# Other tokens' routers inside the loop, a shared bank for the experts' sum, and a new stage order

## The chip, the cores and the metric

The kernel runs on the 8 cores of one Trainium2 chip, one batch row of 256 tokens per core. The time is device microseconds of the slowest core, as a median of runs. The names of the engines in the profile: PE is TensorE, PEld its weight loads, DVE VectorE, ACT ScalarE, POOL GpSimd, SP SyncE (which only issues DMAs here).

## What is computed

```python
x  = L0_attn_x                              # (8, 256, 256): batch, tokens, hidden
xn = _layernorm(x)
s  = attention(xn)                          # 16 key heads, 32 value heads of 128
g  = silu(ffn(xn))
x  = x + s * g

# attention: qkv, z, b, a = xn @ weights; causal convolution of 4 taps over the tokens; silu;
# q, k normalized; then for every value head, over the tokens t:
state = state * d_t;  delta = (v_t - k_t @ state) * beta_t
state = state + outer(k_t, delta);  o_t = q_t @ state
y = o * silu(z);  y = y * rsqrt(mean(y * y) + 1e-6) * norm_w;  out = y @ W_out.T

# ffn: 8 experts, top 2, the router over all tokens
logits = gelu(xn @ rw1) @ rw2;  probs = softmax(logits);  wgt, idx = top_k(probs, 2)
for e in range(8):
    Ye = gelu(xn @ w1[e] + b1[e]) @ w2[e] + b2[e]
    Ce = gelu(b1[e]) @ w2[e] + b2[e]
    for k in range(2):
        mask = idx[..., k] == e
        active = any(mask)                  # over all 8 x 256 tokens
        out = out + active * wgt[..., k:k+1] * where(mask, Ye, Ce)
```

`active` is the one quantity that a core can't tell from its own tokens: an expert counts as soon as any token of any core has chosen it. So each core also runs the norm, the router and the top-2 choice of the seven other batch rows.

## The kernel before, in words

Each core holds its 256 tokens as two tiles of 128. All products with weights are made of three fp16 products: the fp32 weights are cast to a high half on their way in (a DMA that casts, issued by GpSimd) and loaded raw as well (issued by SyncE), and GpSimd subtracts the two to get the low half (`low_half`, L65). Activations are split by ScalarE (high half) and VectorE (low half).

There are two parts, with a barrier between them. The first, `prologue`, does the own norm and transposes, the decays (a chain between ScalarE and VectorE), the own router, the routers of the seven others (`transposes`, `router`, `logits` on TensorE, `xT_hi` and `router_hidden` on ScalarE, `other_normed` and `xT_lo` on VectorE), the two choices (`probabilities`, `softmax`, `choose`, `counts`, steps that wait for each other on one semaphore), and the low halves of the first head's and the first expert's weights.

The second, `main_phase`, is a software pipeline over 16 items. Item j is key head j (with its two value heads) and half an expert, j of 16. Every engine runs its own list of stages, `step`, once per step s; `at_lag(l, stage)` runs the stage for item s - l, if there is one. The lists are written out by hand, and an engine works through its list strictly in order, so a stage that waits holds everything behind it in the queue. Where stages hand data over they use semaphores; `ready` waits for item j, `spare` for the item that used the buffer before.

Stages that matter here: on GpSimd `head_hi` (L812 and L817) and `expert_hi` (L803) issue the casting DMAs, `head_lo` and `expert_lo` subtract, four parts each, `unit` and `rms` are the powers -0.5 of the two norms, `y_unit` (L895) scales the output before TensorE transposes it in `y_T` (L1597). On TensorE, `hidden` (L1404) and `product` (L1418) are the two layers of the half expert, `level_P` and `level_X` grow the inverse of a triangular matrix in seven levels, with a copy by ScalarE (`grow`) and a mask by VectorE between them. PSUM has eight banks: b_P, b_X (two), b_s, one for the experts' sum (`expert_ps`), and three shared ones. Which use of a shared bank follows which is a table, `used_before`, and `take` waits for the readers of the use before.

## Time and profile before

| | before |
|---|---|
| median of 3 runs, us | 506.68 (505.83 to 507.85) |
| the profiled execution's own time, us | 509.74 |
| its span on the slowest core, us | 507.9 (cores: 494.5 to 507.9) |
| granted TensorE clock on that core | 0.937 of full speed |
| busy, us: TensorE, VectorE, ScalarE, GpSimd | 392.3, 349.1, 332.3, 329.1 |
| read from HBM, MB | 74.07 |

The page names each group of instructions by its line and by what it writes and reads. Its column "idle before" is the time in which the engine had nothing to do just ahead of such an instruction, with what ended it. Matmuls overlap, so a busy share of TensorE near 100% is not its peak. The distance between the profiled execution's time and its span is 1.8 us.

### The profile page before, as it was taken

What the parts mean: (1) busy time and instruction counts of PE and PEld (TensorE: products, weight loads), DVE (VectorE), ACT (ScalarE), POOL (GpSimd) and SP (SyncE); (2) the same over time, 40 slices, a digit from 0 to 9 for tenths busy, and PEclk for the clock granted to TensorE, in tenths of its full rate; (3) what the DMA queues carried; (4) which work ended last, traced back from release to release, by engine and by line L of the source; (5) the groups of instructions that cost most, each with busy time, mean ns of one, the idle gap of its engine ahead of it and who ended that gap; (6) DMA issues with size and microseconds to landing.
All of it is one profiled execution on the core that took longest, in us unless ns stands there. A gap on an engine that the chain in (4) does not pass through costs nothing.

```text
span 507.9 us, 11886 instructions; the slowest of 8 cores (494.5 to 507.9 us)
## 1 busy us (share of the span) xinstructions
PE 392.3 (77%) x4170; PEld 330.4 (65%) x4170; DVE 349.1 (69%) x910; ACT 332.3 (65%) x851; POOL 329.1 (65%) x329
## 2 busy tenths in 40 slices
PE   3035908296998989898788898988889699998874
PEld 1024706174776778787677786877768588886752
DVE  3167373466698859587758486978778669988444
ACT  1052306175888869697768596978779678986752
POOL 3027104549687787879687787797979589935321
PEclk9999957788999989899989798999999989998997
DMA  8960007593667636463837264637373935000000
GB/s 176 254 162 1 1 0 150 183 185 109 168 181 158 175 108 148 134 163 101 176 106 172 89 148 133 152 111 172 110 177 90 176 101 95 1 3 1 1 1 21
DMA packets 16905, 58.34 MB, mean 115 GB/s; under 512 B 1832, under 2 KB 6480, under 8 KB 12752
## 3 DMA queue, kind: packets, MB, share of 16 engines
q1 hardware_dynamic: 10064, 40.82, 27.3%
q0 software_dynamic: 6784, 16.78, 18.9%
q8 instruction: 34, 0.56, 0.5%
q14 instruction: 23, 0.19, 0.2%
HBM read 74.07 MB, written 0.29 MB: 146 GB/s over the span
## 4 chain that ended last, share of the span: by engine, by line
POOL 37%; DMA 24%; issue 18%; PE 3%; DVE 1%; POOLq 1%; ACT 0%
DMA front_w_hi<-in_wattn 21%; POOL expert_lo L65 14%; POOL front_w_lo L65 5%; POOL y_rms L889 4%; DMA expert_hi<-in_wexp 3%; POOL y_unit L895 3%; POOL out_w_lo L65 3%; POOL rnorm L860 2%; POOL k_weighted L869 2%; POOL y L883 2%; POOL E_strict_beta L854 1%; PE b_shared L1404 1%; POOL A_lo L875 1%; PE b_shared L1608 0%; POOLq L693 0%
## 5 line engine op out<-in xcount | busy, mean ns | idle before, releaser
L65 POOL TENSOR_TENSOR expert_lo<-weights_raw,expert_hi 128x512 f16<-128x512 f32 x64 | 86.5, 1372 | 10.9 <-DMA expert_hi<-in_wexp 10.9
L1126 DVE SCALAR_TENSOR_TENSOR conv<-b_shared,conv_w,conv 128x255 f32<-128x255 f32 (+2 forms) x192 | 83.0, 474 | 8.4 <-ACT conv L928 7.5
L65 POOL TENSOR_TENSOR front_w_lo<-weights_raw,front_w_hi 128x512 f16<-128x512 f32 x48 | 55.4, 1159 | 48.0 <-DMA front_w_hi<-in_wattn 48.0
L979 ACT CAST X_XT<-b_X 128x256 f16<-128x256 f32 x160 | 60.0, 375 | 8.7 <-PE b_X L1520 8.5
L1205 DVE TENSOR_TENSOR neg_P<-b_P,level_masks 128x128 f16<-128x128 f32 x160 | 45.8, 286 | 23.8 <-PE b_P L1508 23.2
L1508 PE MATMUL b_P<-X_XT,A_hi 128*128 128x64 f16 x384 | 43.5, 195 | 3.6 <-ACT X_XT L979 1.9
L1520 PE MATMUL b_X<-neg_P,X_XT 128*128 128x64 f16 x320 | 40.6, 194 | 5.6 <-DVE neg_P L1205 5.6
L1520 PE MATMUL b_X<-X_XT,neg_P 128*128 128x64 f16 x320 | 40.3, 193 | 0.0
L1034 ACT ACTIVATE yT<-b_shared,norm_w 128x512 f16<-128x512 f32 x16 | 11.0, 688 | 41.6 <-PE b_shared L1597 41.5
L860 POOL TENSOR_TENSOR rnorm<-ssq,minus_half 128x4 f32<-128x4 f32 x16 | 22.7, 1421 | 22.8 <-DVE ssq L1139 22.7
L928 ACT ACTIVATE conv<-b_shared,conv_w 128x256 f32<-128x256 f32 x64 | 26.8, 471 | 15.2 <-PE b_shared L1380 15.0
L1597 PE MATMUL b_shared<-identity,y_unit 128*128 128x128 f32 x64 | 11.8, 315 | 30.6 <-POOL y_unit L895 30.3
L1210 DVE TENSOR_TENSOR residual<-v_tok,b_s 128x256 f16<-128x256 f32 x16 | 6.7, 421 | 41.4 <-PE b_s L1554 41.3
L1418 PE MATMUL expert_ps<-expert_hi,hidden_hi 128*128 128x256 f16 x128 | 34.9, 272 | 0.3
L1418 PE MATMUL expert_ps<-expert_lo,hidden_hi 128*128 128x256 f16 x128 | 34.9, 272 | 0.0
L1418 PE MATMUL expert_ps<-expert_hi,hidden_lo 128*128 128x256 f16 x128 | 34.9, 272 | 0.0
L1520 PEld LDWEIGHTS b_X<-neg_P,X_XT 128*128 128x128 f16 x320 | 28.3, 98 | 8.8 <-DVE neg_P L1205 7.7
L1276 DVE TENSOR_TENSOR hidden_lo<-hidden_gelu,hidden_hi 128x512 f16<-128x512 f32 x32 | 33.9, 1060 | 0.0
L1508 PEld LDWEIGHTS b_P<-X_XT,A_hi 128*128 128x128 f16 x384 | 28.3, 100 | 8.2 <-DVE neg_P L1205 3.8
L1043 ACT ACTIVATE hidden_gelu<-b_shared,b 128x256 f32<-128x256 f32 x64 | 26.9, 471 | 8.0 <-PE b_shared L1404 7.8
L1597 PEld LDWEIGHTS b_shared<-identity,y_unit 128*128 128x128 f32 x64 | 8.0, 160 | 33.6 <-issue 33.6
L1404 PE MATMUL b_shared<-xT_hi,expert_hi 128*128 128x256 f16 x128 | 26.8, 293 | 4.0 <-POOL expert_lo L65 3.0
(274 smaller groups left out, 1468.7 us busy)
## 6 DMA issues: line engine op xcount, KB each, us to landing
weights_raw<-in_wattn SPq DMA_DIRECT2D x16, 1024.0 KB, 6.2
weights_raw<-in_wexp SPq DMA_DIRECT2D x16, 1024.0 KB, 4.8
expert_hi<-in_wexp POOLq DMA_DIRECT2D x16, 512.0 KB, 9.9
front_w_hi<-in_wattn POOLq DMA_DIRECT2D x16, 384.0 KB, 8.4
decay_rows<-decay_scratch SPq DMA_DIRECT2D x16, 256.0 KB, 7.8
out_w_hi<-in_wattn POOLq DMA_DIRECT2D x8, 256.0 KB, 10.6
x_other<-in_x SPq DMA_DIRECT2D x1, 1024.0 KB, 17.9
x_other<-in_x SPq DMA_DIRECT2D x1, 768.0 KB, 20.8
```

Source lines behind the costliest of these rows:

```text
L65: return g.tensor_tensor(S[lo][:, slot, here], S["raw"][:, raw % RAWS, cols], S[hi][:, slot, here], ALU.subtract)
L860: g.tensor_tensor(rn[:], ssq[:], S["half"][:], ALU.pow).then_inc(s_rn, 1)
L928: ins = a.activation(cv[:, m, :], (raw_qk, raw_v)[half][:, m % 2 * T:(m % 2 + 1) * T], ACT.Copy, scale=tap_weight(S, x.j, m, 3))
L979: a.copy(grown(XX[x.q], ch, k), grown(b_X, ch, k)).then_inc(s_X[ch], 1)
L1043: ins = a.activation(g32[:, g, k, :], hid[g][:, k, :], ACT.Gelu, bias=S["b1"][:, n:n + 1])
L1126: ins = v.scalar_tensor_tensor(cv[:, m, old:], src, tap_weight(S, x.j, m, tap), cv[:, m, old:], ALU.mult, ALU.add)
L1205: v.tensor_tensor(new, src, mk.unsqueeze(1).to_broadcast(wide), ALU.mult).then_inc(s_nP[ch], 1)
L1276: v.tensor_tensor(gl[:, g], g32[:, g], gh[:, g], ALU.subtract).then_inc(s_gl[g], 1)
L1404: last = mm(hid[g][:, k, :], w[:, x.j % ERING, first:first + P], xn[:, kk, :], start=(m == 0 and kk == 0), stop=(m == 2 and kk == KH - 1))
L1418: last = mm(b_e[:, t, :], a[:, g, k, t * P:(t + 1) * P], w[:, x.j % ERING, rows:rows + H], start=first, stop=(x.j % 2 == 1 and g == 1 and ...
L1508: last = mm(compact(b_P[:, 2 * ch + w, :], k), Ah[x.q][:, unit(ch, w), :], blocks(XX[x.q][:, ch, 0, w, :], k, 0), start=True, stop=True)
L1520: grow = lambda a, lhs, rhs: mm(blocks(b_X[:, ch, a, w, :], k, a), lhs, rhs, start=False, stop=True, skip_group_check=True)
```

## The change

- The first part keeps the own norm, the own transposes, the decays and the first weights. Both routers and both choices are gone from it, and so are the loads of the others' x. The waits for the small inputs are moved to where they are read (`s_c2`, `s_c3`).
- The seven others become stages of the loop, for items 0 to 6: `other_x` on SyncE, `other_stats`, `other_norm`, `other_lo`, `other_logits` on VectorE, `other_rstd` on GpSimd, `other_hi` and `other_gelu` on ScalarE, `other_T`, `other_router`, `other_logits` on TensorE. The own router is four stages of item 0. The choice for the others is spread over lags 2 to 8 of item 6.
- `expert_ps` is gone. Each half expert's product now goes to one of now four shared banks and is added to `accf` at once (`expert_add` runs for each item, and for each second one before).
- GELU writes its result over its input in PSUM, and the high and low halves are taken from there; the buffer `g32` is gone, so the bank is held until the low half is made.
- All four lists of stages are in a new order (the two `step` pieces at places in the diff are SyncE's and GpSimd's), `used_before` is new, and the ring for the front weights has 3 slots instead of 4.

```diff
-LAG = 5
+LAG = 8
-FRING = 4
+FRING = 3
...
         bank_of = {
-            "qk": 2, "v": 0, "z": 0, "qk_tok": 1, "v_tok": 2, "qk_T": 1, "sims": 1,
-            "out0": 2, "out1": 2, "y_T": 1, "prod": 0, "hidden0": 1, "hidden1": 0, "bias": 0,
+            "qk": 1, "v": 3, "z": 3, "qk_tok": 2, "v_tok": 1, "qk_T": 1, "sims": 0,
+            "out0": 1, "out1": 1, "y_T": 2, "prod": 2, "hidden0": 0, "hidden1": 3, "bias": 1,
+            "other_T": 2, "other_h": 1, "other_l": 0, "own_h": 0, "own_l": 2, "counts": 2, "experts": 0,
+            "tail_gates": 3, "tail_bias": 0, "tail_out": 3,
...
+            "hidden0": [(1, "sims"), (0, "own_h")],
+            "sims": [(0, "other_l"), (0, "experts")],
+            "experts": [(0, "hidden0")],
...
+            def other_x(x):
+                if x.j < NO:
+                    spare(sp, s_oT, x.j, PAIR)
+                    sp.dma_start(xo[x.q][:], A["x"].rearrange("(n p) h -> p n h", p=P)[:, NT * (x.j + 1):NT * (x.j + 2), :]) \
+                        .then_inc(s_xo[x.q], 16)
...
             def step(at_lag):
                 at_lag(0, decay_rows)
                 at_lag(0, expert_raw)
                 at_lag(0, head_raw)
+                at_lag(0, other_x)
...
-                ins = a.activation(g32[:, g, k, :], hid[g][:, k, :], ACT.Gelu, bias=S["b1"][:, n:n + 1])
+                ins = a.activation(hid[g][:, k, :], hid[g][:, k, :], ACT.Gelu, bias=S["b1"][:, n:n + 1])
...
+            def other_norm(x):
+                if x.j < NO:
+                    ready(dve, s_ors, x.j)
+                    for t in range(NT):
+                        last = v.tensor_scalar(xo[x.q][:, t, :], xo[x.q][:, t, :], omv[:, t, 0:1], ors[:, t:t + 1],
+                                               ALU.subtract, ALU.mult)
+                    last.then_inc(s_oxn, 1)
...
             def expert_add(x):
-                if x.j % 2:
-                    e = x.j // 2
-                    ready(dve, s_pr[1], x.j)
+                e = x.j // 2
+                ready(dve, s_pr[1], x.j)
+                dve.wait_ge(s_rt, GATES)
...
             def step(at_lag):
-                at_lag(2, head_hi)
-                at_lag(1, expert_hi)
+                at_lag(1, head_hi)
+                at_lag(0, expert_hi)
```

GpSimd in the middle of the main part, before: one step from the last parts of an expert to the next head's.

```order
L65 TENSOR_TENSOR expert_lo<-weights_raw,expert_hi 128x512 x2
L860 TENSOR_TENSOR rnorm<-ssq,minus_half 128x4
L65 TENSOR_TENSOR expert_lo<-weights_raw,expert_hi 128x512 x2
L889 TENSOR_TENSOR y_rms<-y_mean_sq_eps,minus_half 128x4
L812 DMA front_w_hi<-in_wattn 128x1536
L817 DMA out_w_hi<-in_wattn 128x2x512
L875 TENSOR_TENSOR A_lo<-A,A_hi 128x512
L803 DMA expert_hi<-in_wexp 128x2048
L854 TENSOR_TENSOR E_strict_beta<-E_incl_beta,identity_beta 128x512
L846 TENSOR_TENSOR identity_beta<-identity,gin_beta_cols 128x2x128 x2
L65 TENSOR_TENSOR front_w_lo<-weights_raw,front_w_hi 128x512
L895 TENSOR_TENSOR y_unit<-y,y_rms 128x512
```

GpSimd in the same place after the change.

```order
L780 TENSOR_TENSOR y_rms<-y_mean_sq_eps,minus_half 128x4
L67 TENSOR_TENSOR expert_lo<-weights_raw,expert_hi 128x512
L786 TENSOR_TENSOR y_unit<-y,y_rms 128x512
L67 TENSOR_TENSOR expert_lo<-weights_raw,expert_hi 128x512
L67 TENSOR_TENSOR front_w_lo<-weights_raw,front_w_hi 128x512
L67 TENSOR_TENSOR expert_lo<-weights_raw,expert_hi 128x512
L703 DMA front_w_hi<-in_wattn 128x1536
L67 TENSOR_TENSOR front_w_lo<-weights_raw,front_w_hi 128x512 x2
L745 TENSOR_TENSOR E_strict_beta<-E_incl_beta,identity_beta 128x512
L737 TENSOR_TENSOR identity_beta<-identity,gin_beta_cols 128x2x128 x2
L67 TENSOR_TENSOR out_w_lo<-weights_raw,out_w_hi 128x512
L774 TENSOR_TENSOR y<-o_chunk,silu_z 128x256
```

The DMA of front_w_hi stood some six operations ahead of the first front_w_lo of the same step, with y_unit behind that; now it stands behind the first front_w_lo of a step, for the one after, and y_unit ahead of both.

VectorE in a step of the main part before, from the q and k norms' sum on (neg_P is the mask of a level, ssq and qk_unit the norms of q and k).

```order
L1134 TENSOR_REDUCE ssq<-squares 128x4
L1205 TENSOR_TENSOR neg_P<-b_P,level_masks 128x32x4
L1222 SCALAR_TENSOR_TENSOR R<-b_s,neg_gin_cols,v_tok 128x128 x2
L1139 TENSOR_SCALAR ssq<-ssq 128x4
L1245 TENSOR_SCALAR y_mean_sq_eps<-y_sq_sum 128x4
L1276 TENSOR_TENSOR hidden_lo<-hidden_gelu,hidden_hi 128x512
L1205 TENSOR_TENSOR neg_P<-b_P,level_masks 128x16x8
L1257 TENSOR_TENSOR attn_sum<-attn_sum,b_shared 128x512
L1146 TENSOR_TENSOR qk_unit<-b_shared,rnorm 128x512
```

VectorE after, around the same two norms in a step with one of the other tiles (x_other are its tokens, other_stats and other_mean_var its norm's statistics).

```order
L1150 TENSOR_TENSOR neg_P<-b_P,level_masks 128x64x2
L1237 BN_STATS other_stats<-x_other 128x6 x2
L1241 BN_AGGR other_mean_var<-other_stats 128x2 x2
L1079 TENSOR_REDUCE ssq<-squares 128x4
L1084 TENSOR_SCALAR ssq<-ssq 128x4
L1071 SCALAR_TENSOR_TENSOR conv<-b_shared,conv_w,conv 128x255 x2
L1190 TENSOR_SCALAR y_mean_sq_eps<-y_sq_sum 128x4
L1249 TENSOR_SCALAR x_other<-x_other,other_mean_var,other_rstd 128x256 x2
L1150 TENSOR_TENSOR neg_P<-b_P,level_masks 128x32x4
L1071 SCALAR_TENSOR_TENSOR conv<-b_shared,conv_w,conv 128x254 x2
L1091 TENSOR_TENSOR qk_unit<-b_shared,rnorm 128x512
L1150 TENSOR_TENSOR neg_P<-b_P,level_masks 128x64x2
```

The statistics stand directly ahead of ssq, and the norm of x_other three operations ahead of qk_unit.

## Rows read from the trace of the kernel before

**Rows 1.** The page: TensorE busy in 40 equal slices, in tenths.
```profile
PE   3035908296998989898788898988889699998874
```

**Rows 2.** Timeline (start us, us, engine line op, operands, count), where the first part ends.
```profile
76.00 0.17 DVE L427 TENSOR_TENSOR bias_only_gate<-active_gate,gate 128x16 f32<-128x16 f32 x1
...
76.72 0.59 PE L1380 MATMUL b_shared<-xT_hi,front_w_hi 128*128 128x256 f16 x2 [1.66 <-PEq L78]
```

**Rows 3.** Windows: stretch, us; PE, PEld, DVE, ACT, POOL busy (instructions); clock, DMA share, GB/s.
```profile
40.00:76.60 36.60, 18.57 (x88) 15.70 (x88) 20.90 (x72) 7.03 (x14) 10.97 (x10) 0.85 0.00 0
76.60:108.00 31.40, 19.86 (x145) 14.75 (x146) 13.74 (x28) 13.90 (x24) 16.99 (x18) 0.74 0.73 175
200.00:440.00 240.00, 211.33 (x2418) 182.82 (x2417) 182.25 (x475) 186.16 (x496) 194.16 (x188) 0.96 0.53 130
...
252.00:256.00 4.00, 0.50 (x4) 0.42 (x4) 0.40 (x2) 0.00 (x0) 2.80 (x3) 1.00 0.92 174
256.00:260.00 4.00, 4.00 (x31) 3.21 (x30) 1.17 (x3) 2.00 (x5) 4.00 (x6) 0.57 0.01 1
```

**Rows 4.** One source line, GpSimd: duration ns, first and last start; issue to landing.
```profile
L812 POOL DMA_DIRECT2D front_w_hi<-in_wattn x14: 625/639/639, 100.7 to 421.6; - x14
...
DMA to landing us min/median/max: 4.6/8.4/11.2
```

**Rows 5.** Waits between 200 and 440 us: us in total, times, longest.
```profile
POOL front_w_lo L65 <- DMA front_w_hi<-in_wattn: 29.1, 9, 5.0
PE b_shared L1597 <- POOL y_unit L895: 26.5, 9, 4.8
```

**Rows 6.** Timeline of GpSimd, one step of the main part.
```profile
270.40 0.64 POOL L812 DMA_DIRECT2D front_w_hi<-in_wattn  x1
...
278.98 1.15 POOL L65 TENSOR_TENSOR front_w_lo<-weights_raw,front_w_hi 128x512 f16<-128x512 f32 x1 [3.59 <-DMA front_w_hi<-in_wattn]
280.09 1.04 POOL L895 TENSOR_TENSOR y_unit<-y,y_rms 128x512 f32<-128x512 f32 x1
```

**Rows 7.** DMA of the first 43 us.
```profile
DMA packets 4017, 7.53 MB, mean 175 GB/s; under 512 B 520, under 2 KB 3120, under 8 KB 3632
...
x_other<-in_x SPq DMA_DIRECT2D x1, 1024.0 KB, 17.9
```

**Rows 8.** Timeline of the first part.
```profile
23.04 2.06 DVE L292 BATCH_NORM_STATS2 ln_stats<-x_other 128x6 f32<-128x256 f32 x6 [13.14 <-DMA x_other<-in_x]
...
36.82 0.20 DVE L388 TENSOR_SCALAR neg_gin_cols<-gin_beta_cols 128x64 f32<-128x64 f32 x1
...
47.77 4.58 POOL L65 TENSOR_TENSOR expert_lo<-weights_raw,expert_hi 128x512 f16<-128x512 f32 x4
...
49.22 2.12 DVE L302 TENSOR_SCALAR x_other<-x_other,ln_mean_var,ln_rstd 128x256 f32<-128x256 f32 x2
```

**Rows 9.** The chain of waits (start us, us, what).
```profile
124.13 2.72 PE b_shared L1404 x12
127.04 1.32 PE b_shared L1404 x12
```

**Rows 10.** Timeline of the first part, GpSimd idle.
```profile
56.93 0.73 DVE L302 TENSOR_SCALAR x_other<-x_other,ln_mean_var,ln_rstd 128x256 f32<-128x256 f32 x2
```

**Rows 11.** Timeline of GpSimd in the fill.
```profile
94.33 2.26 POOL L65 TENSOR_TENSOR expert_lo<-weights_raw,expert_hi 128x512 f16<-128x512 f32 x2 [10.94 <-DMA expert_hi<-in_wexp]
...
112.02 2.28 POOL L65 TENSOR_TENSOR front_w_lo<-weights_raw,front_w_hi 128x512 f16<-128x512 f32 x2 [6.78 <-DMA front_w_hi<-in_wattn]
```

**Rows 12.** Groups by form, 200 to 440 us: count, busy us, mean ns, idle before.
```profile
L1276 DVE TENSOR_TENSOR hidden_lo<-hidden_gelu,hidden_hi 128x512 f16<-128x512 f32 x19 | 19.0, 998 | 0.0
...
L1043 ACT ACTIVATE hidden_gelu<-b_shared,b 128x256 f32<-128x256 f32 x36 | 15.1, 471 | 1.8 <-PE b_shared L1404 1.7
...
L1151 DVE TENSOR_TENSOR qkT<-b_shared,qkT 128x512 f16<-128x512 f32 x9 | 6.1, 676 | 0.0
...
L1291 DVE SCALAR_TENSOR_TENSOR ffn_sum<-expert_ps,gate,ffn_sum 128x256 f32<-128x256 f32 x10 | 4.3, 476 | 0.0
```

More of the change, by code:

```diff
@@ L474, in _ @@
             last.then_inc(s_gt, 1)
-            logits(0)
-            for p in range(1, NPAIR):
-                if p + 1 < NPAIR:
-                    transposes(p + 1)
-                router(p)
-                if p > 1:
-                    logits(p - 1)
-            logits(NPAIR - 1)
-            pe.wait_ge(s_r, COUNTED)
-            pe.wait_ge(s_cst, 7)
-            mm(pct, ones[:], own.cnt[:], start=True, stop=False)
-            mm(pct, ones[:], oth.cnt[:], start=False, stop=True).then_inc(s_cnt, 1)
 def main_phase(nc, A, S, NB, NHK):
@@ L563, in main_phase @@
         b_s = bank("b_s", [P, 4, P])
-        b_e = bank("expert_ps", [P, NT, H])
-        shared = [bank(f"b_shared{i}", [P, 512]) for i in range(3)]
+        shared = [bank(f"b_shared{i}", [P, 512]) for i in range(4)]
         units = lambda bk: bk[:].rearrange("p (u t) -> p u t", u=4)
@@ L719, in take @@
             for back, before in used_before[use]:
-                if 0 <= x.j - back < NJ:
+                first, end = items.get(before, (0, NJ))
+                if first <= x.j - back < end:
                     for s in readers[before]:
-                        ready(nc.tensor, s, x.j - back)
+                        ready(nc.tensor, s, x.j - back - first)
                     return
@@ L1114, in _ @@
+            act.wait_ge(S["s_c2"], 32)
             drive(step)
@@ L1408, in product @@
             def product(x, g):
+                if g == 0:
+                    take(x, "experts")
                 ready(pe, s_gl[g], x.j)
-                if x.j and x.j % 2 == 0 and g == 0:
-                    pe.wait_ge(s_facc, x.j // 2)
                 for k in range(2):
@@ new lines, in other_router, with other_logits @@
+            def other_router(x):
+                if x.j < NO:
+                    take(x, "other_h")
+                    ready(pe, s_ol, x.j)
+                    router(other_h, xoh, xol).then_inc(s_orr, 1)
+            def other_logits(x):
+                if x.j < NO:
+                    take(x, "other_l")
+                    ready(pe, s_ohc, x.j)
+                    for t in range(NT):
+                        last = mm(other_l[:, t], h1[:, t * P:(t + 1) * P], rw2, start=True, stop=True)
+                    last.then_inc(s_olg, 1)
@@ new lines, in own_router, with own_logits, count @@
+            def own_router(x):
+                if x.j == 0:
+                    take(x, "own_h")
+                    router(own_h, xh, xl).then_inc(s_wrr, 1)
+            def own_logits(x):
+                if x.j == 0:
+                    take(x, "own_l")
+                    pe.wait_ge(s_whc, 1)
+                    for t in range(NT):
+                        last = mm(own_l[:, t], h1w[:, t * P:(t + 1) * P], rw2, start=True, stop=True)
+                    last.then_inc(s_wlg, 1)
+            def count(x):
+                if x.j == NO - 1:
+                    take(x, "counts")
+                    pe.wait_ge(s_rt, COUNTED)
+                    mm(counted, ones[:], own.cnt[:], start=True, stop=False)
+                    mm(counted, ones[:], oth.cnt[:], start=False, stop=True).then_inc(s_cnt, 1)
```

836 lines of the change are left out of this document (465 added, 371 removed).

## The prediction

> **What bounds the kernel now.** I read the page from the top and then asked for stretches. The page shows no engine busy for more than 77% of the span, and TensorE's slices say why [rows 1]: in the first seven (of 12.7 us each) it is mostly idle, and from then on 80 to 90% busy. So there are two questions: what the first 77 us are, and what keeps the rest from 100%.
>
> The front, by the timeline in order of time: the own tile's norm, transposes and decay chain, then the routers of the seven other tokens' tiles as one long chain, then the top-2 choice in 34 tiny VectorE operations, each waiting for the one before. The main part's first matmul starts at 76.72 [rows 2]. In the last 36.6 us before it TensorE was busy for 18.6, ScalarE for 7.0, GpSimd for 11.0, and DMA for nothing [rows 3]. It is a latency chain, which leaves every engine half idle.
>
> The main part, by the windows: from 200 to 440 us TensorE was busy for 211 of 240, GpSimd for 194, ScalarE 186, VectorE 182 [rows 3]. The period of the loop comes from GpSimd's issue of front_w_hi, once a step: 100.7 to 421.6 over 13 intervals, 24.7 us [rows 4]. Per period that makes TensorE 21.7, GpSimd 20.0, ScalarE 19.2, VectorE 18.8, so TensorE is idle for 3.0 us in each. The waits of the same stretch say for what: it waits 26.5 us in all for y_unit, 2.7 a period, and GpSimd waits 29.1 for the DMA of front_w_hi, 3.0 a period [rows 5]. The timeline of GpSimd joins the two: the DMA is issued at 270.40, its first reader front_w_lo starts at 278.98 after 3.59 idle, and y_unit stands behind that reader in the queue [rows 6]. Nothing else that TensorE waits for in that stretch comes to 3 us in all. The wait has a second price, in the clock: in 252 to 256 TensorE was busy for 0.5 of 4 us, and in 256 to 260 its granted clock was 0.57, near its lower level of 1.2 GHz [rows 3].
>
> **The start of the main part.** After the change the first part ends when GpSimd has split the first head and the first expert, or when the decay chain ends, whichever is later. Transfers: until about 36 us 7.53 MB had come in [rows 7]. Without the other tokens (seven tiles of 256 KB, the first four in one load [rows 7], 1.79 MB) and the second head's raw weights (1.05 MB), which nothing there waits for, 4.7 MB are left; at 7.53 / 36 = 0.21 MB/us they have landed at 22 us. Then four expert_lo, 4.6 us [rows 8]; the four parts for the head fit in before. With 0.7 us from the last operation to the first matmul (76.00 to 76.72 [rows 2]): 27.5. The decay chain now stands behind VectorE's wait of 13.14 us for the other tokens and their statistics, which end at 25.10, and finishes at 36.82 + 0.20: 12 us [rows 8]. Both go, the statistics too, so it starts some 13 earlier and ends near 24. I take 28, which is 48.7 earlier. Bounds: 24.5 if transfers are never late, 33 if all that is left (5.7 MB) has to land first: -52 to -44.
>
> **The period.** The list of stages on all engines is rewritten, and the order on GpSimd is what counts: head_hi is now issued one step ahead (lag 1, for head j+2), so about 19 us pass until its reader, against 8.4 to landing [rows 4]; y_unit stands ahead of head_lo; expert_hi is issued a step earlier too. Both waits above lose their cause. What is late next is TensorE itself: 21.7 of work in a period, and engines at 20.0 and 19.2 beside it, with hand-overs of which some will be late. I let three quarters of the 2.7 us come back, 2.0 a period, and count 13 periods: -26. Bounds: nothing (another wait takes its place) and TensorE's own work. With the clock at its upper level throughout (the mean was 0.96) that work is about 20.8, so a period of 21.1 with 0.3 of waits: -3.6 x 13 = -47.
>
> **The routers, now inside the loop.** Seven rounds, in steps 1 to 8. TensorE: by the prologue's window 18.6 us for six rounds and the rest, some 3 us a round, at the lower of two rates: twelve matmuls of 256 columns take 2.72 us or, three microseconds later in the same stage, 1.32 [rows 9]. At the upper rate I estimate three fifths of 3: 1.8, of which the six matmuls of the router are 0.65. VectorE: statistics 2 x 0.34 [rows 8], means 0.2, the norm, the low half 0.68 (the form of qkT [rows 12]), a copy 0.2. The norm took 0.73 for two when GpSimd was idle, at 56.93, but 2.12 when it was splitting weights, at 49.22 [rows 8, 10], and in the main part GpSimd is busy for 20 of 24.7: I take 2.0, in sum 3.8 a round.
> This is what the Trainium skill says in "SBUF — State Buffer", section "Who interferes with whom": a tensor_scalar in a two-port mode and a GpSimd operation cannot hold their shared ports together, one blocks for the whole instruction. The trace agrees, with 0.73 against 2.12; by 0.73 a round would be 2.5 us of VectorE.
> ScalarE and GpSimd get an estimated 1.0 each. TensorE is nearest its limit, so its 1.8 is the price: two rounds fall in the fill, where it idles, five do not: +9. The late end of VectorE's 3.8 (its slack is 5.9 a period) and the other tokens' x, which SyncE issues behind the raw weights, add an estimated half us in each of the five: +2.5. The choice for the own tile (17 operations like the one of 0.17 [rows 2]) lies in the fill, where VectorE is busy for 14 of 31 us and ScalarE too [rows 3], beside three table loads more. The choice for the others is 20 operations of 0.3 and 4 more, 7 us of VectorE, in three places of steps 8 to 12 and in front of stages that others wait for: half, +3.5. If no slack covers these things (3.8 x 7 + 7 + 4), it is +38; if all of them do, +0.
>
> **The fill and the end.** Before, GpSimd waited in the fill 10.9 us for expert_hi, which it had only just issued at 77.11, and then 6.8 for front_w_hi [rows 11]. The first stays (the same issue at the start of the main part), the second goes; the first similarities come half a step later in the program. From first matmul to last store a head passes 4.9 steps in both orders. I take -2.5.
>
> **GELU in place and the experts' sum.** hidden_lo now reads PSUM and SBUF instead of twice SBUF: 998 ns now, 676 for the low half of qkT, which has just these operands [rows 12]. Twice a step, -0.65. The experts' sum is added once a tile instead of once in two, +0.95 / 2 per step [rows 12]. They cancel: 0. GELU now reads and writes PSUM; no row has ScalarE writing there. The nearest row is 471 for the same from PSUM to SBUF [rows 12], four times a step; a tenth more or less would be 0.2 a step, in a queue with 5.5 of slack. I take 0.
> The Trainium skill's "ScalarE: Activation LUTs", section "Step-by-step: what each stage is for", calls PSUM the faster destination for ScalarE. No run here shows it; by it the sum would be up to 3 us lower (0.2 in 16 steps).
> The dedicated bank is gone: hidden0, the products, the logits and the similarities take turns in one bank, and a waiting matmul holds all of TensorE's queue behind it. In that bank a turn is 1.3 hidden, 1.3 table load, 0.9 GELU, 0.6 cast, 0.7 low half, 2.6 products, 1.0 add, 0.7 logits, 0.8 similarities, 1.7 for A and M: by these rows and estimates about 12 us of 23. That fits, with half left for queues.
>
> **Sum.** The profiled execution took 509.7 (span 507.9 and 1.8 around it): -48.7 -26 +9 +2.5 +3.5 -2.5 = 447.5. The median of the runs shown is 3.1 lower, at 506.7, which makes 444.4: I say **445**.
>
> **Rivals.**
> 1. *Another wait takes the place of the one removed*, the period stays at 24.7. For it: seven more stages in three queues, one bank less, and four engines near 80%. Against it: the wait was one DMA's, 3.0 a period, and its cause is removed. Price: no -26, 473 on the profile's basis, about 470.
> 2. *TensorE is the bound and the clock stays up*: without pauses of 4 us the granted clock does not fall, the period is 21.1. For it: rows 3, where the low clock follows the idle stretch. Against it: seven rounds have their own waits. Price: -47 instead of -26, 424.
> 3. *The shared bank decides* and the kernel is slower than before. One place: product 0 waits for the low half of hidden0, whose GELU sits behind ScalarE's queue, and similarities for the add of that same product; TensorE stands still twice a period. It has to lose what was gained, (48.7 - 12.5) / 13 = 2.8 us over the old period. At 28.5 us, with two stops of 3.4 each: 447.5 + 13 x 5.8 = 523, about 520. For it: the turn of 12 us holds if each engine is free just then, and and they are busy for 80%. Against it: even half of each turn lost would fit in 23.
> 4. *The routers cost the whole of their work* (+38 instead of +15), since the stages stand in strict queues: 470 on the profile's basis, 467.
>
> **How the numbers follow.** Forecast 0.52, rival 1 0.14, rival 2 0.16, rival 3 0.03, rival 4 0.12, a remainder of 0.03 somewhere between these and no change. The forecast's own range is 432 to 460. To leave out no more than 2 in 10 it must reach to both sides: 422 to 475. Faster by over 0.5% (what a measurement here tells from no change, 2.5 us) is everything but rival 3 and a crumb of the remainder: 0.96; same 0.01; slower 0.03.
>
> **What would show it.** The start: the first projection matmul between 24 and 33 us. The period: distance of two issues of front_w_hi near 22.7, with no idle before front_w_lo by its DMA and none before TensorE's transposes of y_unit; granted clock 0.98 or more. The routers: the first seven periods longer than the later ones by 2 to 3 us, the norm near 2 us for two. The bank: hidden_lo at 0.68, and no wait of TensorE above 0.5 a period on hidden_lo, ffn_sum or A. I am wrong if the later periods are still above 24, or the first matmul comes after 35.

## The result and the profile after

The changed kernel takes **449.35 us** (median of 4 runs, 448.29 to 450.76), the kernel before 507.26 beside it: a ratio of 0.886 with a 95% interval of 0.8825 to 0.890, 58 us less. The profiled execution took 448.29, with a span of 446.3.

The page says first where it went. These are TensorE's busy tenths and granted clock in 40 slices of 11.2 us each (before: [rows 1], slices of 12.7 us), and the busy totals:

```profile
PE 377.7 (85%) x4170; PEld 321.7 (72%) x4170; DVE 361.1 (81%) x932; ACT 333.1 (75%) x855; POOL 309.8 (69%) x340
...
PE   0143979798999999999999999999968999987783
...
PEclk9997899889999999999999999999969999999856
```

The first part, six slices before (3, 0, 3, 5, 9 and 0 tenths), takes two and a half now. One slice in the last third, the 30th (324 to 335 us), has a 6 in both lines: a stop with a low clock. It comes back below. The last three slices have a clock of 0.8, 0.5 and 0.6.

The start, in the timeline (start us, us, engine line op, operands, count, and in brackets the idle time before it); the last row answers to the second of [rows 2], the third to neg_gin_cols of [rows 8]:

```profile
18.22 3.55 POOL L67 TENSOR_TENSOR front_w_lo<-weights_raw,front_w_hi 128x512 f16<-128x512 f32 x3 [8.21 <-DMA out_w_hi<-in_wattn]
...
23.23 4.62 POOL L67 TENSOR_TENSOR expert_lo<-weights_raw,expert_hi 128x512 f16<-128x512 f32 x4
...
23.75 0.82 DVE L268 TENSOR_SCALAR neg_gin_cols<-gin_beta_cols 128x64 f32<-128x64 f32 x1
...
28.55 0.58 PE L1480 MATMUL b_shared<-xT_hi,front_w_hi 128*128 128x256 f16 x2 [5.71 <-PEq L77]
```

The decay chain ends at 24.57, GpSimd's last split for the first expert at 27.85, and 0.7 us later the main part begins. So the transfers and the splits behind them end the first part, as forecast. The eight splits run from 18.22 on without a pause.

The loop is best measured on one instruction that every head executes: VectorE's write of A, twice a head, 32 in all. Its line, of before and then of after (min, median and max in ns, first and last start in us):

```profile
L1173 DVE TENSOR_TENSOR A<-b_shared,E_strict_beta x32: 414/420/426, 108.0 to 466.2; 128x256 f32<-128x256 f32 x32
```

```profile
L1118 DVE TENSOR_TENSOR A<-b_shared,E_strict_beta x32: 411/414/425, 62.1 to 402.5; 128x256 f32<-128x256 f32 x32
```

With the first matmul and the end of the span this cuts both executions into four pieces, here on the slowest core of each, whose time counts:

| piece | before | after | change | forecast |
|---|---|---|---|---|
| start to first matmul | 76.7 | 28.6 | -48.2 | -48.7 |
| first matmul to first A (fill) | 31.3 | 33.5 | +2.2 | |
| first A to last A (15 heads) | 358.2 | 340.4 | -17.8 | -26 + 15 = -11 |
| last A to the end | 41.7 | 43.8 | +2.1 | -2.5 with the fill |
| span | 507.9 | 446.3 | -61.6 | -62.2 |

The sum fits better than its parts: the loop gained 7 us more than forecast, and fill and end lost 4.3 where 2.5 were to come back. The same pieces on all eight cores of these two executions say which of this is the kernel's and which is the one core's. Medians, before and after, with the range in brackets:

| piece | before | after |
|---|---|---|
| start to first matmul | 76.7 (75.8 to 77.0) | 28.9 (28.4 to 29.3) |
| fill | 30.5 (27.6 to 31.6) | 33.7 (33.1 to 34.4) |
| first A to last A | 352.3 (349.5 to 358.2) | 340.2 (336.1 to 340.5) |
| last A to the end | 41.7 (40.4 to 42.7) | 41.6 (41.3 to 43.8) |
| span | 500.2 (494.5 to 507.9) | 443.8 (440.2 to 446.3) |

In the median core the loop gained 12.1 us, near the forecast's 11, the fill lost 3.2 and the end nothing. The slowest core gained 5 us more than the median one, since the spans of the cores lie within 6.1 us after the change and within 13.4 before. What brings them together no run here separates. Inside the loop GpSimd's issue of front_w_hi, once a step, shows how the seven router rounds count (answers to [rows 4]):

```profile
L703 POOL DMA_DIRECT2D front_w_hi<-in_wattn x14: 568/635/635, 30.6 to 324.5; - x14
...
73.64 0.64 POOL L703 DMA_DIRECT2D front_w_hi<-in_wattn  x1
...
193.49 0.64 POOL L703 DMA_DIRECT2D front_w_hi<-in_wattn  x1
...
324.50 0.64 POOL L703 DMA_DIRECT2D front_w_hi<-in_wattn  x1
```

Five periods with a round take 119.85, which is 24.0 each; the six later ones 131.01, 21.8 each. No instruction of the loop waits for this transfer any more, where before it was 29.1 us in one stretch [rows 5]. In the window of 200 to 330 us all engines are closer together, and VectorE has come up beside TensorE (busy us of PE, PEld, DVE, ACT, POOL; clock, DMA share, GB/s):

```profile
200.00:330.00 130.00, 121.59 (x1433) 105.83 (x1432) 120.65 (x309) 112.32 (x295) 111.45 (x115) 0.98 0.63 158
```

### The profile page after: what moved, and what is told of

The parts are those of the page before. It is cut to its first block, busy times and chain, and to the rows that moved or that the text cites. A ratio compares the mean times of both kernels' runs of the same rounds, so it can differ in the third digit from the quotient of the medians.

```text
span 446.3 us, 11960 instructions; the slowest of 8 cores (440.2 to 446.3 us)
## 1 busy us (share of the span) xinstructions
PE 377.7 (85%) x4170; PEld 321.7 (72%) x4170; DVE 361.1 (81%) x932; ACT 333.1 (75%) x855; POOL 309.8 (69%) x340
## 4 chain that ended last, share of the span: by engine, by line
PE 42%; issue 17%; DVE 15%; DMA 7%; ACT 6%; POOL 4%; SPq 0%; POOLq 0%; DVEq 0%; ACTq 0%
DMA x_other<-in_x 7%; PE b_shared L1480 7%; PE b_shared L1518 6%; PE b_shared L1504 4%; DVE conv L1071 4%; PE b_X L1682 3%; PE b_shared L1492 3%; PE b_shared L1770 3%; DVE neg_P L1150 2%; PE b_shared L1734 2%; PE b_P L1670 2%; PE b_shared L1655 1%; ACT L944 1%; POOL y_rms L780 1%; PE b_shared L1646 1%
## 5 line engine op out<-in xcount | busy, mean ns | idle before, releaser
L67 POOL TENSOR_TENSOR expert_lo<-weights_raw,expert_hi 128x512 f16<-128x512 f32 x64 | 74.0, 1160 | 5.8 <-DMA expert_hi<-in_wexp 5.5
L1670 PE MATMUL b_P<-X_XT,A_hi 128*128 128x64 f16 x384 | 43.8, 196 | 10.2 <-DVE neg_P L1150 6.8
L745 POOL TENSOR_TENSOR E_strict_beta<-E_incl_beta,identity_beta 128x512 f32<-128x512 f32 x16 | 20.3, 1269 | 38.7 <-DVE E_incl_beta L1105 38.7
L1518 PE MATMUL b_shared<-expert_hi,hidden_hi 128*128 128x256 f16 x128 | 35.5, 277 | 0.0
L1518 PE MATMUL b_shared<-expert_lo,hidden_hi 128*128 128x256 f16 x128 | 35.5, 277 | 0.0
L1518 PE MATMUL b_shared<-expert_hi,hidden_lo 128*128 128x256 f16 x128 | 35.4, 277 | 0.0
L1480 PE MATMUL b_shared<-xT_hi,front_w_hi 128*128 128x256 f16 x128 | 26.4, 291 | 8.9 <-PEq L77 5.7
L944 ACT ACTIVATE b_shared<-b_shared,b 128x256 f32<-128x256 f32 x64 | 26.0, 444 | 9.5 <-PE b_shared L1504 9.3
L1770 PE MATMUL b_shared<-out_w_hi,yT 128*128 128x256 f16 x128 | 26.3, 292 | 2.1 <-DVE yT L1197 1.7
L1480 PE MATMUL b_shared<-xT_lo,front_w_hi 128*128 128x256 f16 x128 | 26.4, 291 | 0.0
L1480 PE MATMUL b_shared<-xT_hi,front_w_lo 128*128 128x256 f16 x128 | 26.4, 291 | 0.0
```

What stands on the lines that cost most here:

```text
L67: return g.tensor_tensor(S[lo][:, slot, here], S["raw"][:, raw % RAWS, cols], S[hi][:, slot, here], ALU.subtract)
L944: ins = a.activation(hid[g][:, k, :], hid[g][:, k, :], ACT.Gelu, bias=S["b1"][:, n:n + 1])
L1480: last = mm(to[:, m % 2 * T:(m % 2 + 1) * T], w[:, slot, k * 768 + m * P:k * 768 + (m + 1) * P], xn[:, k, :], start=(n == 0 and k == 0), s ...
L1518: last = mm(experts[:, t, :], a[:, g, k, t * P:(t + 1) * P], w[:, x.j % ERING, rows:rows + H], start=first, stop=(g == 1 and k == 1 and m ...
L1670: last = mm(compact(b_P[:, 2 * ch + w, :], k), Ah[x.q][:, unit(ch, w), :], blocks(XX[x.q][:, ch, 0, w, :], k, 0), start=True, stop=True)
L1770: last = mm(prod[:, ch * H:(ch + 1) * H], yT[:, a, 2 * ch + w, :], wt[:, slot, w * H:(w + 1) * H], start=(w == 0 and m == 0), stop=(w == 1 ...
```

## The experiments

Twelve kernels ran, two of them the changed kernel again as a yardstick. Ratios are to the kernel before, run in the same job (508.9, 512.7 and 508.2 us in the three jobs); across jobs I compare the ratios and not the times. "A to A" is the stretch from first to last A on the slowest core of the profiled execution, and then the median of its eight cores; the kernel before has 358.2 and 352.3, the changed kernel above 340.4 and 340.2.

| kernel | us | ratio, interval | A to A | median core |
|---|---|---|---|---|
| changed, again | 449.5 | 0.882, 0.878 to 0.886 | 338.9 | 338.6 |
| changed, third time | 449.0 | 0.884, 0.880 to 0.887 | 339.3 | 338.2 |
| before, transfer issued a step earlier | 480.7 | 0.939, 0.931 to 0.948 | 323.2 | 319.1 |
| before, y_unit ahead of the splits | 484.6 | 0.950, 0.941 to 0.958 | 333.1 | 330.3 |
| changed, GELU's result in SBUF | 467.1 | 0.917, 0.914 to 0.921 | 356.9 | 355.4 |
| changed, one router round | 441.6 | 0.863, 0.857 to 0.870 | 329.7 | 329.8 |
| the same, GELU's result in SBUF | 459.9 | 0.905, 0.901 to 0.909 | 348.6 | 348.5 |
| changed, four gate operations late | 442.0 | 0.870, 0.866 to 0.873 | 331.9 | 332.3 |
| changed, x_other's load first | 448.1 | 0.880, 0.877 to 0.884 | 339.8 | 338.6 |
| changed, transfer issued later | 443.5 | 0.869, 0.859 to 0.878 | 336.8 | 332.8 |
| changed, gates late and load first | 441.8 | 0.870, 0.866 to 0.874 | 334.6 | 331.1 |
| changed, all three edits | 444.5 | 0.874, 0.871 to 0.878 | 335.7 | 333.2 |

### Yardstick

> The changed kernel as it is, run beside the next three as their yardstick. Every theory: 449 us, 448 to 451.

> The changed kernel unchanged, as the yardstick of the three runs beside it: 448 to 452 us.

Measured: 449.52 and 448.99. On the slowest cores the first A stands at 65.5 and 63.2 us, and at 62.1 in the profile above, so a difference of 3 us there between two runs says nothing. The median cores of the three differ by 0.2 us in the fill and by 2.0 from A to A.

### The kernel before, with the transfer issued one step earlier

```diff
-                at_lag(2, head_hi)
+                at_lag(1, head_hi)
```

> The kernel before, with one edit: the transfer front_w_hi is issued one step earlier on GpSimd's queue, at the same place of the step, so that GpSimd never waits for its landing (29.1 us of waits in 200 to 440). Theory A, the prediction's: the period of 24.7 us was set by the transfer's landing and by the order on GpSimd's queue; without the wait it falls by about 1 to 2 us, the run is 13 to 26 us faster. Theory B: VectorE and GpSimd slow one another, so the period is set by their work, and GpSimd's waits for the transfer were slack behind a wait for TensorE; the run is within 5 us of before. The issues of front_w_hi (14 of them) give the period.

Measured: ratio 0.939, some 31 us less. More than either theory. The line of A in this kernel:

```profile
L1173 DVE TENSOR_TENSOR A<-b_shared,E_strict_beta x32: 411/419/426, 114.0 to 437.2; 128x256 f32<-128x256 f32 x32
```

A to A is 323.2, 35.0 less than before, 2.3 a head (33.2 and 2.2 in the median core): this edit alone takes the loop further down than the whole change did (340.4), because it has no router rounds in it. Six us are given back ahead of the first A (114.0 against 108.0). The timeline of GpSimd's fill has them: GpSimd's wait of 16.90 stands where [rows 11] had 10.94, since the transfers for heads are now issued ahead of expert_hi.

```profile
75.91 0.61 POOL L812 DMA_DIRECT2D front_w_hi<-in_wattn  x1 [24.75 <-POOLq L78]
...
77.24 0.57 POOL L803 DMA_DIRECT2D expert_hi<-in_wexp  x1
...
100.36 2.26 POOL L65 TENSOR_TENSOR expert_lo<-weights_raw,expert_hi 128x512 f16<-128x512 f32 x2 [16.90 <-DMA expert_hi<-in_wexp]
```

### The kernel before, with y_unit ahead of the splits

```diff
                 at_lag(1, entering)
+                at_lag(5, y_unit)
...
-                at_lag(5, y_unit)
```

> The kernel before, with one edit: y_unit stands ahead of the splits of the projections' weights on GpSimd's queue and no longer behind them, so TensorE's transposes of y_unit (26.5 us of waits in 200 to 440) need not wait for the transfer that the splits wait for. Theory A: this wait set the period with the transfer; the run is 10 to 25 us faster. Theory B: the wait is only the last of several that come due together; 0 to 8 us faster, and another wait takes its place on TensorE.

Measured: ratio 0.950, some 25 us less, theory A. GpSimd still waits for the transfer here, but TensorE no longer does:

```profile
POOL front_w_lo L65 <- DMA front_w_hi<-in_wattn: 20.3, 9, 4.1
...
PE b_X L1520 <- DVE neg_P L1205: 4.7, 6, 1.3
```

Between 200 and 440 us the largest wait of TensorE is 4.7 us in all, where y_unit had cost 26.5 [rows 5]. So most of the price was that y_unit stood behind the wait in the queue: from A to A this edit gives 22.0 of the other's 33.2 us in the median core (25.1 of 35.0 on the slowest). The remaining 10 or 11 belong to the wait itself or to what else stands behind it. That is the prediction's reading of [rows 6], now shown, for the larger part, by moving one of the two at a time.

### The changed kernel, with the GELU's result in SBUF

Beside the lines shown, GELU waits until its buffer is free, and the bank is released when GELU has read it, no longer when hidden_lo has.

```diff
-    a.activation(hid[g][:, k, :], hid[g][:, k, :], ACT.Gelu, ...)
+    a.activation(g32[:, g, k, :], hid[g][:, k, :], ACT.Gelu, ...)
...
-    v.tensor_tensor(gl[:, g], hid[g], gh[:, g], ALU.subtract)
+    v.tensor_tensor(gl[:, g], g32[:, g], gh[:, g], ALU.subtract)
```

> The changed kernel with one part undone: GELU writes to a buffer in SBUF again, and both halves are made from there; order, banks and routers stay. Theory A (the shorter period comes from GpSimd's order, with the weights' DMA a step ahead, and GELU in place cancels out): hidden_lo back from 0.68 to about 1.0 us, expert_lo on GpSimd from 1.16 towards 1.37, the time 449 to 453. Rival B (the period is shorter because hidden_lo no longer holds a read port that GpSimd needs, which gave both engines about 1 us a step): 12 steps or more at +1 to +2 us, so 461 to 475.

Measured: 467.14 against 449.52, 17.6 us slower. The groups of 200 to 330 us (count, busy us, mean ns, idle before), first of the changed kernel, then of this one:

```profile
L67 POOL TENSOR_TENSOR expert_lo<-weights_raw,expert_hi 128x512 f16<-128x512 f32 x24 | 27.7, 1155 | 0.1
...
L1223 DVE TENSOR_TENSOR hidden_lo<-b_shared,hidden_hi 128x512 f16<-128x512 f32 x12 | 8.1, 677 | 0.0
```

```profile
L67 POOL TENSOR_TENSOR expert_lo<-weights_raw,expert_hi 128x512 f16<-128x512 f32 x22 | 27.2, 1238 | 0.1
...
L1226 DVE TENSOR_TENSOR hidden_lo<-hidden_gelu,hidden_hi 128x512 f16<-128x512 f32 x11 | 18.7, 1701 | 0.0
```

One VectorE operation on the same shape takes 677 ns when one operand is in PSUM and 1701 when both are in SBUF, and GpSimd's expert_lo is longer beside it (1238 against 1155). In the kernel before it was 998 in the mean [rows 12], and that mean hides two cases. Of the two in each step one took 0.68 to 0.69 us and the other 1.33 to 1.40:

```profile
264.26 0.68 DVE L1276 TENSOR_TENSOR hidden_lo<-hidden_gelu,hidden_hi 128x512 f16<-128x512 f32 x1
...
268.22 1.34 DVE L1276 TENSOR_TENSOR hidden_lo<-hidden_gelu,hidden_hi 128x512 f16<-128x512 f32 x1
```

In this kernel both are long, 1.46 and 2.14 in the step from 104 us on. Over the run the place in PSUM saves VectorE 22.4 us on it (44.1 against 21.7, 32 of them).

The Trainium skill, "SBUF — State Buffer", section "Who interferes with whom", says that a VectorE instruction with two SBUF inputs contends with a GpSimd instruction that reads SBUF, and one with at most one SBUF input, outside VectorE's two-port modes, does not. This case agrees, with 1701 against 677 ns.

### One router round instead of seven, and the GELU again

The first keeps the load, norm, transposes, router and logits of one of the seven other tiles and leaves out six; the choice for the others still runs, on logits that VectorE sets to zero for the six.

```diff
-                if x.j < NO:
+                if x.j < NR:      # NR = 1
```

> The changed kernel with one of the seven rounds for another tile's router (load, norm, transposes, router, logits), the other six left out, the choice for the others kept: output differs. Six rounds less. Theory A (a round costs the 1.8 us of TensorE's work plus a little, 2.2 us a period as read from the distances of front_w_hi): 10 to 14 us faster, 436 to 440. Theory B (rounds cost the whole work of all engines, 3 or more us each, rival 4): 18 us faster or more. Theory C (a round is hidden in waits): within 4 us.

Measured: 441.6 us and ratio 0.863. The ratio is 2.1 points below the changed kernel's 0.884, 10.6 us for six rounds; but the two ratios come from different jobs, and the times themselves differ by only 7.4 to 7.9. From A to A the median cores differ by 8.4 to 10.4 us, 1.4 to 1.7 a round. This is nearest to theory A, at or below the lower end of its 10 to 14, and excludes the 18 of theory B. It is an upper figure, since the four gate operations of the next experiment took 4.3 us here and 6.0 in the changed kernel.

> The kernel with one of the seven rounds (six tiles' router work left out, output differs), and the GELU's result written to SBUF as in the kernel before. With all seven rounds that edit cost 17.6 us. Theory A (interaction: the GELU's place only makes room on VectorE for the routers' work; without it the period is set elsewhere): 0 to 6 us slower than with one round and the GELU in place, 441 to 448. Theory B (additive: the GELU's place is worth the same whatever else runs): 15 to 18 us slower, 456 to 460.

Measured: 18.9 us more from A to A (348.6 against 329.7; 18.7 in the median core), and in the ratios 4.2 points, 21 us. Theory A, which I had formed since the kernel before does so well with a GELU in SBUF, is wrong: the GELU's place costs the same with or without the rounds, within 2 us. Hidden_lo is even longer here, 1588 ns in the mean of the run. The kernel before, with one edit and the GELU in SBUF, needs 323.2 from A to A, this kernel 348.6, 25 us more. One router round (1.4 to 1.7) and the gate operations (7.5 at the most, by the next experiment) are some of it. VectorE's busy time in hidden_lo is 50.8 us here and 32.8 there, so I read most of the rest as the new order, which puts hidden_lo beside GpSimd's splits. That isn't shown: the two kernels also differ in the banks and in how often the experts' sum is added. Whether the GELU in PSUM would gain anything in the old order wasn't tried, since there the next user of the bank stands ahead of hidden_lo.

### The four gate operations, three steps later

```diff
-LAG = 8
+LAG = 11
...
+            def active_gates(x):
+
+                if x.j == NO - 1:
                     dve.wait_ge(s_act, 1)
...
                 at_lag(8, actives)
+                at_lag(11, active_gates)
```

> The changed kernel with the last four operations of the choice (active gates, 128x16) moved from lag 8 to lag 11 of item 6, that is three steps later, where GpSimd has no weights left to split. In the trace of the changed kernel these four took 1.0, 1.1, 1.1 and 2.9 us instead of the 0.17 each that they took in the first part. Theory A (each waits for a GpSimd operation that holds the shared read port): they take about 0.2 us each, and 2 to 5 us go, 444 to 447. Rival D (VectorE has slack there, the delay is hidden): 448 to 450.

Measured: 442.04 against 449.52, 7.5 us faster, more than was expected. This is the slice with the 6. VectorE there, in the changed kernel:

```profile
321.18 0.16 DVE L1356 TENSOR_SCALAR active<-b_shared 128x16 f32<-128x16 f32 x1
321.38 0.98 DVE L1273 TENSOR_TENSOR active_gate<-active,own_first_prob 128x16 f32<-128x16 f32 x1
322.40 1.08 DVE L1273 TENSOR_TENSOR active_w<-active,own_second_prob 128x16 f32<-128x16 f32 x1
323.51 1.07 DVE L1273 TENSOR_TENSOR active_gate<-active_gate,active_w 128x16 f32<-128x16 f32 x1
324.62 2.85 DVE L1273 TENSOR_TENSOR bias_only_gate<-active_gate,gate 128x16 f32<-128x16 f32 x1
327.39 0.28 DVE L1150 TENSOR_TENSOR neg_P<-b_P,level_masks 128x128 f16<-128x128 f32 x1
```

and GpSimd beside it:

```profile
321.18 1.15 POOL L67 TENSOR_TENSOR expert_lo<-weights_raw,expert_hi 128x512 f16<-128x512 f32 x1
322.29 1.14 POOL L67 TENSOR_TENSOR front_w_lo<-weights_raw,front_w_hi 128x512 f16<-128x512 f32 x1
323.40 1.14 POOL L67 TENSOR_TENSOR expert_lo<-weights_raw,expert_hi 128x512 f16<-128x512 f32 x1
324.50 0.64 POOL L703 DMA_DIRECT2D front_w_hi<-in_wattn  x1
325.16 2.27 POOL L67 TENSOR_TENSOR front_w_lo<-weights_raw,front_w_hi 128x512 f16<-128x512 f32 x2
```

Read the ends. Each of the four ends within 0.1 us of one of GpSimd's splits (322.36 and 322.33, 323.48 and 323.43, 324.58 and 324.54, 327.47 and 327.43). The same operation took 0.17 when GpSimd was idle [rows 2]; here it lasts until one of GpSimd's splits ends. The first row, which reads PSUM, is not held: 0.16. The neg_P behind them is what TensorE waits for, 5.1 us, on each of the eight cores, and then the clock falls:

```profile
327.73 0.29 PE L1670 MATMUL b_P<-X_XT,A_hi 128*128 128x64 f16 x2 [5.13 <-DVE neg_P L1150]
...
320.00:325.00 5.00, 2.60 (x31) 2.13 (x31) 4.86 (x9) 2.87 (x8) 5.00 (x6) 0.98 0.28 57
325.00:330.00 5.00, 2.27 (x19) 1.97 (x20) 4.67 (x7) 1.04 (x3) 2.40 (x3) 0.50 0.78 252
330.00:335.00 5.00, 5.00 (x50) 4.17 (x49) 3.84 (x10) 2.77 (x10) 0.00 (x0) 0.84 0.21 41
```

TensorE is busy for 4.9 us of ten, and the granted clock goes to 0.50, the lower level of 1.2 GHz. Three steps later, where GpSimd has nothing left to split, the same operation is as short as the prologue's, and the clock of 320 to 335 us is 1.00:

```profile
386.55 0.17 DVE L1273 TENSOR_TENSOR bias_only_gate<-active_gate,gate 128x16 f32<-128x16 f32 x1
```

The four operations took 5.98 and now take 0.68, which is 5.3 of the 7.5. The remaining 2 are about what the clock costs by an estimate from these rows: 2.27 us of TensorE's work at 0.50 lose 1.1, and 5.00 at 0.84 lose 0.8.

### x_other's load ahead of the weights'

```diff
                 at_lag(0, decay_rows)
+                at_lag(0, other_x)
                 at_lag(0, expert_raw)
                 at_lag(0, head_raw)
-                at_lag(0, other_x)
```

> The changed kernel with SyncE's order altered: in each step the other tile's x is issued ahead of the two loads of raw weights, not behind them. In the trace of the changed kernel VectorE stood 5.2 us in the fill for that load (18.1 us from issue to landing) and 1.5 once later. Theory A (this wait ended last there): the load lands in under 8 us and 3 to 6 us go, 443 to 446. Rival C (what is behind it, expert_hi or the q and k norms, is as late): 448 to 450.

Measured: 448.12 against 449.52, 1.4 us and within the intervals. The wait that it removes is in the changed kernel's fill, with the load issued at 29.85 and landed 18.1 us later:

```profile
47.98 0.76 DVE L1237 BATCH_NORM_STATS2 other_stats<-x_other 128x6 f32<-128x256 f32 x2 [5.18 <-DMA x_other<-in_x]
```

It is gone, and GpSimd waits 4.8 us for weights_raw in its place. First matmul to first A is 33.9, no shorter, and in the median core 33.2 against 33.7 to 33.9. What makes the fill 33 us stays open; it is not this load.

### The transfer issued later in the changed kernel, and the edits together

```diff
+                at_lag(2, head_hi)
                 at_lag(2, other_rstd)
...
-                at_lag(1, head_hi)
```

> The changed kernel with the transfer front_w_hi issued a step later on GpSimd's queue, as far ahead of its splits as in the kernel before, the rest unchanged. Theory A (the place of the issue was what the gain in the period came from): the waits of GpSimd for the transfer return, 1 to 2 us a period, 13 to 26 us slower. Theory B (the period comes from the GELU's place and VectorE's work): under 6 us slower.

Measured: 443.5 us, ratio 0.869, some 6 to 7 us *faster*, where theory A had 13 to 26 slower and theory B up to 6 slower. The waits for the transfer do come back, 7.5 us on the profiled core and up to 27.0 on another, but y_unit now stands ahead of the splits, so TensorE hardly sees them. With y_unit ahead, the transfer's place no longer sets the period: the gain in the loop needs mostly one of the two edits and not both.

The gain is in the gate operations, and the other cores show it better than the profiled one. On seven of the eight GpSimd now waits for front_w_hi just there, and after the first of the four operations it holds nothing up. Core 0 of this kernel, first VectorE and then GpSimd:

```profile
322.94 0.70 DVE L1273 TENSOR_TENSOR active_gate<-active,own_first_prob 128x16 f32<-128x16 f32 x1
323.67 0.18 DVE L1273 TENSOR_TENSOR active_w<-active,own_second_prob 128x16 f32<-128x16 f32 x1
```

```profile
322.45 1.16 POOL L67 TENSOR_TENSOR expert_lo<-weights_raw,expert_hi 128x512 f16<-128x512 f32 x1
324.95 1.16 POOL L67 TENSOR_TENSOR front_w_lo<-weights_raw,front_w_hi 128x512 f16<-128x512 f32 x1 [1.35 <-DMA front_w_hi<-in_wattn]
```

The four take 1.2 us in all on these cores instead of 6.0, and TensorE waits 0.3 to 0.4 us for the neg_P behind them instead of 5.1. On the profiled core, the slowest, GpSimd did not have to wait; there the four took 0.69, 1.08, 1.07 and 1.07, TensorE waited 3.1, and the clock of 325 to 330 us was 0.78 instead of 0.50. On this core four splits follow one another directly, and each lets one operation through at its end. The 2.85 of the changed kernel is another case: the operation starts beside GpSimd's issue of front_w_hi and is let in only when both splits behind the issue have ended. All traces of the changed order in which an operation starts beside that issue show 2.85 or 2.86. Why it isn't let in between the two, none of them shows.

> The changed kernel with x_other's load issued ahead of the weights' on SyncE's queue, and the four small gate operations three steps later, when GpSimd has no splits left. Alone they gave 1.4 and 7.5 us. If they add: 440 to 441. If the late operations alone carry it: 442.

> As the one before, and front_w_hi's transfer issued later in GpSimd's order (just ahead of other_rstd, lag 2), which alone took the kernel to 443.5. Theory A: that gain was the small gate operations' only (their last fell from 2.85 to 1.07 us, since an issue stood between GpSimd's splits and no longer there), so it adds nothing here: 440 to 442. Theory B: the later issue helps by itself, 436 to 439.

Measured: 441.82 for two edits and 444.48 for three, against 448.99 beside them. The second theory for the first, and neither for the second. The load's place adds nothing to the late gates. The later transfer, which gained 6 to 7 us where the gates stood in the loop, costs 2.7 where they don't: so its gain was the gates', and without them it has only its own waits (24.0 us of GpSimd's between 60 and 400 us, and 2.0 of A behind E_strict). From A to A the median cores say the same: 332.8 with the transfer later and 332.3 with the gates late, against 338.2 to 340.2, and 333.2 with all three edits.

**Faster than both kernels:** the changed kernel with the gate operations late, 442.0 (ratio 0.870), and with the load first too, 441.8. They can't be told apart; the first is the smaller edit.

## Why the prediction held, and where it didn't

**The start.** 28.55 against 28, and the decay chain ended at 24.6 (near 24 was said). The mechanism held, the transfers and the splits behind them, but the two terms are not the ones of the sum: the prediction let the last transfer land at 22 and put four splits behind it. In the trace expert_lo starts at 23.23 directly behind the head's four parts, with no wait for a transfer. What counted was the landing at 18.2 and eight splits in a row, 9.6 us. That both ways give 28 is in part luck.

**The loop's wait.** The mechanism was right: the order on GpSimd's queue, with y_unit behind the splits that wait for a transfer. The size was too small. "I let three quarters of the 2.7 us come back, 2.0 a period, and count 13 periods": measured alone, in the kernel before, it is 2.3 a head over 15 heads, 35 us instead of 26 (2.2 and 33 in the median core). Two errors there: the front_w_hi issues span 13 intervals but 16 heads pass, so that 15 periods lie between first and last A, and a little more of the wait came back than the 2.0. The period read from those issues was 22.6 over the whole stretch, 22.7 forecast, but this agreement is a mixture: 24.0 with routers and 21.8 without.

**The GELU in place.** "They cancel: 0" was the worst term. In the new order the edit is worth 17.6 us by itself. The step that failed is taking hidden_lo's price before (998 ns, [rows 12]) for the price that it would have had in the new order: there it is 1.4 to 1.7 us in the mean. I used the row where hidden_lo stood, although the prediction weighed just this interference for the norm of x_other. It did little harm to the sum. From A to A in the median core, 33.2 us of the wait, less the 8.4 to 10.4 of six rounds and the 6 to 8 of the gate operations, leave 15 to 19, and 12 to 14 were measured. So the new order, the banks and the experts' sum together cost a few us more than the GELU's place brings. How that splits was not measured, and that it came out so small is luck.

**The routers.** A round costs 1.4 to 1.7 us from A to A, near TensorE's estimated work of 1.8; the +9 and +2.5 for all stand against 8.4 to 10.4 for six. The norm of x_other was 1.2 us for two (mean 602 ns, median 410, up to 1282) and not 2.0: in five of the seven rounds the two were not held (0.73 us), in two they were (1.74 and 2.44).

**The choice for the others.** +3.5 was half of some 7 us of VectorE's work, and it was too small. Its operations on 14 tiles took 0.24 to 0.36 each, as priced; what they cost in the time was not measured. The four small ones behind them cost 7.5 us by themselves, since they met GpSimd and TensorE waited for what stood behind them. The prediction had them as "4 more", about 1 us of the 7.

**Fill and end.** -2.5 was wrong in sign for the fill: +2.2 on the slowest core, +3.2 in the median core, and on every core of the three traces of the changed kernel the fill is longer than on any core before (32.8 to 36.0 against 27.6 to 31.6). What makes it longer stays open; it is not the load of x_other. The end is the same in the median core. The 2.1 us are those of the slowest core alone, and there the clock was lower than in the kernel before:

```profile
466.00:508.00 42.00, 29.81 (x284) 23.13 (x282) 21.32 (x54) 20.34 (x67) 9.99 (x11) 0.91 0.02 7
```

```profile
402.00:446.00 44.00, 30.95 (x242) 23.01 (x241) 19.59 (x51) 19.88 (x66) 10.00 (x11) 0.75 0.02 7
```

242 matmuls keep TensorE busy for 1.1 us longer than 284 did, at a mean granted clock of 0.75 instead of 0.91. From the last A on, four other cores of this execution had 0.85, and an end of 41.3 or 41.4 us; this one had 0.74 and 43.8.

**The rivals.** Another wait did appear (neg_P behind the gates), but once and not in each period. The clock stayed up from 130 us to 320, as the second rival has it, and the later periods of 21.8 are between its 21.1 and the forecast's 22.7. The shared bank never decided: between 60 and 405 us TensorE waits 2.7 us in all for bias_only_cols and 1.3 for ffn_sum, which release banks, 0.3 us a head, though once 1.6. Routers at the whole of their work are excluded by the run with one round. The prediction had no term for the spread of the cores, which gave 5 us.

## What to carry to other kernels

A wait on an in-order queue costs what stands behind it. Before pricing a transfer, look which ready instruction is queued behind its reader, and move that one first; in the kernel before, either of two one-line moves gave 25 to 31 us by itself, where the whole change gave 58.

A duration is that of an instruction in its place. When the order is rewritten, a VectorE operation with both operands in SBUF takes from its own time up to the length of GpSimd's instructions beside it, so price it at both ends, put its operand in PSUM, or place it where GpSimd is idle.

A sum that comes out right can hold two wrong terms; only undoing one edit at a time shows them. And the profile of the slowest core is one of eight: where it says something that a run contradicts, as with the later transfer, look at the others.

## What the runs showed of the hardware

- Four VectorE operations of 128x16 with both inputs in SBUF took 0.98, 1.08, 1.07 and 2.85 us beside GpSimd's splits, and 0.17 each with GpSimd idle; each ended with one of GpSimd's instructions. In four splits that followed each other directly one waiting operation was let in at the end of each (0.69, 1.08, 1.07, 1.07 us); one that started beside GpSimd's issue of a transfer was let in only after both splits behind it (2.85).
- A large one is held too: hidden_lo took 0.68 us with an operand in PSUM and 0.67 to 2.19 with both in SBUF (median 1.46).
- GELU from PSUM to PSUM took ScalarE 444 ns for 128x256, from PSUM to SBUF 471. This is in the direction that "ScalarE: Activation LUTs" of the Trainium skill names in its section "Step-by-step: what each stage is for", and small: 27 ns each, 64 times, and 0.9 us of ScalarE's busy time over the run (26.0 against 26.9).
- One stall of VectorE had a price on TensorE beyond itself: the granted clock was 0.50 in the 5 us in which TensorE was busy for 2.3 (after a wait of 5.1), and 0.84 in the next 5, in which it was busy throughout.
